# Fewer filling products ahead of the first product, first loads in another order, and each wait made once, where it is first needed

### Which function is being tuned?

```python
def reference(x, ctx_1024, ...):          # x: (4, 512, 128), ctx: (4, 77, 128)
    # L0: y = LN1(x); x += attn(y, y) @ Wo1 + bo1; x += attn(LN2(x), ctx) @ Wo2 + bo2
    #     a, g = split(LN3(x) @ Wff1 + bff1); x += (a * g * sigmoid(1.702 g)) @ Wff2 + bff2
    # L1: x = LN1(x + mha(x, x)); x = LN2(x + mha(x, ctx))
    #     x = LN3(x + relu(x @ w1 + b1) @ w2 + b2)
    # L2: x = LN(x + mha(x, ctx))
    # L3: as L0 with a GELU gate, and q, k, v and the softmax rounded to 8-bit integers
    # attn and mha: softmax(scale * q @ k.T) @ v for each head
    return x
```

### What does the change do?

The numbers of the plan for the arrival of x and of the weights change, the load of `head_of` goes behind the first weights, ScalarE waits for the vectors ahead of its first use of them, and each engine skips a wait for a count that it has already waited for. Of the waits that one step makes, the one expected last is put last. ScalarE's wait for the earlier reader of a slot of probabilities goes; TensorE has done that reading ahead of the score product that ScalarE also waits for. The remaining parts of the diff are more exchanges of two waits of one step, and `Waits` around the queues of TensorE, ScalarE and VectorE, as shown for GpSimd.

```diff
@@ -319,7 +319,7 @@
     "cross_times_v": (1203, 1204, 1223, 1233),
     "cross_moved": (1199, 1232),
     "store": (1280, 1282)}
-X_LOADED, WEIGHTS_LOADED, FIRST_LOADS_ISSUED = (4.9, 5.7), (6.0, 14.3), 5.5
+X_LOADED, WEIGHTS_LOADED, FIRST_LOADS_ISSUED = (3.0, 4.9), (6.9, 15.3), 5.5
 SWITCH = {"spread": "half", "x_score": "rows", "x_score_t": "rows", "int_score": "rows", "score": "half", "score_t": "half", "times_v": "quarter", "x_times_v": "quarter", "int_times_v": "quarter", "cross_times_v": "quarter"}
 SWITCH_TAKES = 0.1
 FIRST_CLEARED, FIRST_BUILT = 10.7, 1.2
@@ -856,6 +856,18 @@
             rows_free[p.turns.index(args)] = done
 
 
+class Waits:
+
+    def __init__(self, engine):
+        self.engine, self.reached = engine, {}
+
+    def wait_ge(self, semaphore, count):
+
+        if self.reached.get(semaphore, 0) < count:
+            self.engine.wait_ge(semaphore, count)
+            self.reached[semaphore] = count
+
+
 class Steps:
 
 
@@ -1047,9 +1059,9 @@
                 sp.dma_start(X[:, 0, :], x_in[:, 0, :]).then_inc(*mark("x_load0", 0, 16))
                 sp.dma_start(center[:, :], center_in).then_inc(*mark("center_load", (), 16))
                 sp.dma_start(V[:, :], v_in).then_inc(vectors_loaded, 16)
-                sp.dma_start(head_of[:, :], head_in).then_inc(*mark("head_of_load", (), 16))
                 sp.dma_start(X[:, 1, :], x_in[:, 1, :]).then_inc(*mark("x_load1", 1, 16))
                 load_weights(0)
+                sp.dma_start(head_of[:, :], head_in).then_inc(*mark("head_of_load", (), 16))
                 sp.wait_ge(*at("select_cleared", ()))
                 for b in range(GROUPS):
                     r = slice(32 * b, 32 * b + 32)
@@ -1072,7 +1084,8 @@
                     sp.wait_ge(*at(f"stored{u}", ()))
 
             @block.gpsimd
-            def _(pool):
+            def _(gpsimd):
+                pool = Waits(gpsimd)
                 nc.gpsimd.memset(mean_w[:, :], 1.0 / DM).then_inc(built, 1)
                 nc.gpsimd.memset(eps[:, :], EPS).then_inc(built, 1)
                 nc.gpsimd.memset(highest[:, :], MAGIC + 255.0).then_inc(built, 1)
...
@@ -1380,8 +1394,7 @@
                         emptied((kind, args))
                         for b in range(GROUPS):
                             pe.wait_ge(*at(f"select_load{b}", ()))
-                        for part, name in enumerate(("hi", "mid", "lo")):
-                            pe.wait_ge(*at(f"{w}_{name}", (a, s)))
+                        pe.wait_ge(*at(f"{w}_lo", (a, s)))
                         for b in range(PAIR):
                             for part in range(PARTS):
                                 for c in range(HALVES):
@@ -1509,15 +1522,16 @@
                         i.then_inc(*mark("int_pv", args))
 
             @block.scalar
-            def _(act):
+            def _(scalar):
+                act = Waits(scalar)
                 nc.scalar.preload_act_table_set("natural_log_exp_and_others")
-                act.wait_ge(vectors_loaded, 16)
                 act.wait_ge(built, 4)
                 for kind, args in p.of("scalar"):
                     if kind == "square":
+                        if args[0] in CENTRED:
+                            act.wait_ge(*at("vectors_centred", ()))
                         act.wait_ge(*at("centered", args))
                         if args[0] in CENTRED:
-                            act.wait_ge(*at("vectors_centred", ()))
                             nc.scalar.activation(mine(SQ, kind, args), half(("center", args)), ACT.Square,
                                                  bias=centred_col(CENTRED[args[0]])).then_inc(*mark("squared", args))
                         else:
@@ -1534,6 +1548,7 @@
                         a, s, w = args
                         act.wait_ge(*at(f"to_{w}", (a, s)))
                         dst, src = parts[:, s, 0 if w == "q" else 5, :], half((f"to_{w}", (a, s)))
+                        act.wait_ge(vectors_loaded, 16)
                         if a in BIASED:
                             nc.scalar.activation(dst, src, ACT.Identity, bias=col(f"{a}.b{w}")).then_inc(
                                 *mark(f"{w}_hi", (a, s)))
@@ -1577,8 +1592,6 @@
                         a, s, e, i = args
                         place = p.place["x_score_t", (a, s, i)][e]
                         act.wait_ge(*at("x_scored_t", (a, s, i)))
-                        if p.place_before["probs", args]:
-                            act.wait_ge(*at(*p.place_before["probs", args]))
                         nc.scalar.activation(P[0:CTX, p.place["probs", args], :].rearrange("p (b q) -> p b q", b=HALVES),
                                              banks[0:CTX, place:place + HALVES, :], ACT.Exp, scale=SCALE[a]).then_inc(
                             *mark("x_exp", args))
@@ -1586,15 +1599,13 @@
                         a = args[0]
                         place = p.place["score_t", args]
                         act.wait_ge(*at("scored_t", args))
-                        if p.place_before["probs", args]:
-                            act.wait_ge(*at(*p.place_before["probs", args]))
                         nc.scalar.activation(P[:, p.place["probs", args], :].rearrange("p (e q) -> p e q", e=PAIR),
                                              banks[:, place:place + PAIR, :], ACT.Exp, scale=SCALE[a]).then_inc(*mark("exp", args))
                     elif kind == "out_copy":
                         a, s, g = args
-                        act.wait_ge(*at(*pv_done(a, s, g)))
                         if a in AFTER_KEPT:
                             act.wait_ge(*at("projected", (AFTER_KEPT[a], s)))
+                        act.wait_ge(*at(*pv_done(a, s, g)))
                         nc.scalar.activation(OS[:, s, g, :], half(("pv_bank", args)), ACT.Copy).then_inc(
                             *mark("out_copied", args))
                     elif kind == "out_reciprocals":
...
@@ -1696,11 +1709,12 @@
                     elif kind == "normalise":
                         n, s = args
                         gain, bias, to = LAYER_NORMS[n]
-                        dve.wait_ge(*at("rstd", args))
                         scaled = mine(H, kind, args)
                         if n in FOLDED_NORMS:
+                            dve.wait_ge(*at("centred_copy", args))
+                        dve.wait_ge(*at("rstd", args))
+                        if n in FOLDED_NORMS:
                             x = mine(X, kind, args)
-                            dve.wait_ge(*at("centred_copy", args))
                             nc.vector.scalar_tensor_tensor(x, scaled, col(gain), mine(RS, kind, args), ALU.mult,
                                                            ALU.mult).then_inc(*mark("norm_scaled", args))
                             dve.wait_ge(*at("norm_scaled", args))
...
@@ -1907,28 +1920,28 @@
 
                         a, s, g = args
                         i, old = group_before(args)
+                        if old:
+                            dve.wait_ge(*at("attn_out" if direct(old[0], old[2]) else "attn_out_pool", old))
                         if direct(a, g):
                             dve.wait_ge(*at(*pv_done(a, s, g)))
                         else:
                             dve.wait_ge(*at("out_copied", args))
-                        if old:
-                            dve.wait_ge(*at("attn_out" if direct(old[0], old[2]) else "attn_out_pool", old))
                         nc.vector.stream_shuffle(SUMS[:, i, :], half(("pv_bank", args)) if direct(a, g) else OS[:, s, g, :],
                                                  SUM_ROWS).then_inc(*mark("out_sums", args))
                     elif kind == "out_scale":
                         a, s, g = args
                         i, _ = group_before(args)
-                        dve.wait_ge(*at("out_reciprocals", args))
                         if a in AFTER_KEPT:
                             dve.wait_ge(*at("projected", (AFTER_KEPT[a], s)))
+                        dve.wait_ge(*at("out_reciprocals", args))
                         nc.vector.tensor_tensor(OS[:, s, g, :], half(("pv_bank", args)), SUMS[:, i, :], ALU.mult).then_inc(
                             *mark("attn_out", args))
                     elif kind == "x_add":
                         a, s = args
-                        dve.wait_ge(*at("projected", args))
                         x = mine(X, kind, args)
                         if a in KEPT:
                             dve.wait_ge(*at("center_read", (NORM_AFTER[a], s)))
+                        dve.wait_ge(*at("projected", args))
                         nc.vector.scalar_tensor_tensor(x, half(("project", args)), col(OUT_BIAS[a]), x, ALU.add,
                                                        ALU.add).then_inc(*mark("x_add", args))
                     elif kind == "gated":
...
```

More of the change, by code:

```diff
@@ L1157, in _ @@
             @block.tensor
-            def _(pe):
+            def _(tensor):
+                pe = Waits(tensor)
```

(27 more changed lines are left out.)

### What does the profiler show before the change?

One profiled execution on the slowest core, in us unless ns is written; L12 is line 12 of the kernel. 1 busy time (PEld: TensorE's weight loads), 2 busy tenths in 40 slices (PEclk: granted clock), 3 DMA queues, 4 the chain that ended last, 5 costly groups with the idle time before them and its releaser, 6 DMA issues.

```text
span 303.6 us, 7618 instructions; the slowest of 8 cores (300.8 to 303.6 us)
## 1 busy us (share of the span) xinstructions
PE 277.4 (91%) x2778; PEld 172.7 (57%) x2778; DVE 226.6 (75%) x495; ACT 226.3 (75%) x424; POOL 65.0 (21%) x111
## 2 busy tenths in 40 slices
PE   8899999999999999999999989898998778979886
PEld 7766433444557775333343557474667455757676
DVE  3779999876566799899968463535548999998754
ACT  3759888978569779688996935655661899997785
POOL 8040101314003100000000600000000559674630
PEclk9979999999999999799999999999999999999999
DMA  6991000000000000000000000000000000000000
GB/s 122 232 299 65 0 3 2 2 0 2 2 2 1 1 2 2 0 2 2 2 0 3 1 2 2 1 2 0 2 0 2 1 2 0 3 2 2 1 2 18
DMA packets 3395, 6.03 MB, mean 20 GB/s; under 512 B 800, under 2 KB 2080, under 8 KB 3360
## 3 DMA queue, kind: packets, MB, share of 16 engines
q1 hardware_dynamic: 3360, 5.54, 6.8%
HBM read 5.41 MB, written 0.13 MB: 18 GB/s over the span
## 4 chain that ended last, share of the span: by engine, by line
PE 58%; DVE 27%; ACT 8%; issue 6%; POOL 0%; DVEq 0%; ACTq 0%; POOLq 0%
PE banks L1429 8%; DVE neg_max L1866 7%; DVE neg_max L1958 5%; PE banks L1316 5%; PE banks L1179 4%; PE banks L1416 4%; PE banks L1348 4%; PE banks L1375 4%; PE banks L1290 4%; PE banks L1307 3%; PE banks L1257 3%; PE banks L1211 3%; PE banks L1202 3%; DVE L0s_terms L1880 2%; PE banks L1389 2%
## 5 line engine op out<-in xcount | busy, mean ns | idle before, releaser
L1866 DVE TENSOR_REDUCE neg_max<-banks 128x2 f32<-128x1024 f32 x64 | 76.2, 1219 | 6.1 <-PE banks L1375 5.6
L1591 ACT ACTIVATE probs<-banks 128x1024 f32<-128x1024 f32 x64 | 63.0, 1022 | 8.9 <-PE banks L1416 8.4
L1179 PE MATMUL banks<-mean_weights 128*128 128x128 f32 x232 | 37.9, 294 | 2.6 <-POOL complement L1079 1.2
L1429 PE MATMUL banks<-probs,v_ones 128*32 128x256 f32 x512 | 38.0, 394 | 0.1
L1179 PEld LDWEIGHTS banks<-mean_weights 128*128 128x128 f32 x232 | 32.5, 200 | 8.9 <-issue 3.0
L1635 ACT ACTIVATE probs<-banks,neg_max_scaled,quant_scalars 128x512 f32<-128x512 f32 x32 | 24.7, 783 | 6.8 <-POOL neg_max_scaled L1147 6.6
L1582 ACT ACTIVATE probs<-banks 77x1024 f32<-77x1024 f32 x24 | 23.5, 1013 | 3.9 <-PE banks L1295 3.9
L1132 POOL TENSOR_TENSOR hidden<-hidden,out_sums 128x256 f32<-128x256 f32 x4 | 2.9, 729 | 96.9 <-ACT out_sums L1606 96.9
L1755 DVE TENSOR_REDUCE neg_max<-banks 128x8 f32<-128x616 f32 x24 | 18.2, 794 | 7.1 <-PE banks L1257 7.1
L1454 PE MATMUL banks<-identity,probs 128*128 128x128 f32 x128 | 19.0, 281 | 4.4 <-POOL probs L1154 2.3
L1154 POOL TENSOR_SCALAR probs<-probs,prob_reciprocals 128x512 f32<-128x512 f32 x32 | 21.8, 692 | 3.9 <-DVE prob_reciprocals L1966 3.8
(11 more groups left out here) (183 smaller groups left out, 578.3 us busy)
## 6 DMA issues: line engine op xcount, KB each, us to landing
weights<-weights_in SPq DMA_DIRECT2D x3, 512.0 KB, 11.6
weights<-weights_in SPq DMA_DIRECT2D x3, 256.0 KB, 8.8
weights<-weights_in SPq DMA_DIRECT2D x1, 704.0 KB, 8.3
weights<-weights_in SPq DMA_DIRECT2D x1, 448.0 KB, 9.6
weights<-weights_in SPq DMA_DIRECT2D x2, 192.0 KB, 7.6
term_rows<-term_rows_in SPq DMA_DIRECT2D x4, 96.0 KB, 4.3
weights<-weights_in SPq DMA_DIRECT2D x1, 320.0 KB, 10.7
x<-x_t SPq DMA_DIRECT2D x2, 128.0 KB, 2.8
```

The source lines that it names most:

```text
L1179: nc.tensor.matmul(banks[:, place, 0:128], mean_w[:, :], mean_w[:, :], start=True, stop=True)
L1429: i = nc.tensor.matmul(half(("pv_bank", (a, s, pair)))[VW * j:VW * j + VW, :], v_tile(a, kt)[:, GROUP * g + j, :], head_probs(args, j), st ...
L1591: nc.scalar.activation(P[:, p.place["probs", args], :].rearrange("p (e q) -> p e q", e=PAIR), banks[:, place:place + PAIR, :], ACT.Exp, sc ...
L1866: nc.vector.tensor_reduce(nmax[:, ATTENTIONS.index(a), s, u, h:h + PAIR], banks[:, place:place + PAIR, :], AX.X, ALU.max, negate=True).the ...
```

### How fast was the old version?

| | |
|---|---|
| time, median of 3 | 304.69 us |
| profiled execution, its own time | 305.42 us |
| its span on the slowest core (core 0) | 303.6 us |
| spans of the 8 cores | 300.8 to 303.6 us |
| TensorE (PE) busy | 277.4 us, 91% of the span |
| VectorE (DVE) / ScalarE (ACT) busy | 226.6 us / 226.3 us, 75% each |
| GpSimd (POOL) busy | 65.0 us, 21% |
| chain that ended last | PE 58%, DVE 27%, ACT 8%, issue 6% |
| first product on x (L1202) | at 5.54 us |
| second weight load (704.0 KB) issued | at 7.27 us |
| DMA busy in 14.7 to 17.0 us | share 0.99, 288 GB/s |

### What was predicted before the run?

The prediction took TensorE to bound the kernel, busy for 277.4 of 303.6 us. Its terms summed as 304.69 - 0.1 - 0.5 - 0.3 = 303.8 us, range 302.4 to 305.0.

### What happened to the run time?

Slower: a run takes 1.3% more time than it did.

The changed kernel takes 309.00 us (median of 4 runs, 308.37 to 309.19), the kernel before, timed beside it, 304.81 us. The ratio is 1.0126, 95% interval 1.0104 to 1.0148: it is 1.3% slower. The quotient of the two medians, 1.0137, lies inside that interval. The ratios leave out one execution of 323.42 us and one of 332.45 us further down, in which one die had a lower granted clock; the medians are of all executions. The profiled execution took 309.19 us, with spans of 303.5 to 307.4 us on the cores; the slowest was core 3 (before: 302.4 us).

What follows compares the result with a forecast made beforehand.

Steps and rivals of the forecast that it cites:

- one wait fewer behind the last event: Handing over between engines, over the whole span: skipped waits were to gain 0.3 to 0.8 us, an estimate.
- The first hold: TensorE's start, 12 filling products (4.35 us): about half as many start the first product on x up to 2.0 us sooner.
- The second hold: Folded biases await the second weight load: about 2.3 us in place of 0.9, leaving 0 to 0.3 us direct gain.
- a dip spared: TensorE's lower clock behind the second weight load costs about 1.6 us; filling the gap may spare 0.3 us on average.
- The way given for the other side: TensorE, idle longer ahead of the second weight load, gets the lower clock twice as long: 1.6 us more, 305.8 us.

### Why was the prediction wrong?

The forecast was 303.8 us, faster, with a range of 302.4 to 305.0; the kernel took 309.00 us against 304.81.

**The main cause, which the forecast had no term for.** The change put the wait for the gate product last of three ahead of the gate's activation on ScalarE. In the traces the wait made first stays with the activation, and the others are made ahead of the table load of 1.28 us that stands before it. So the load, which had run while TensorE made the product, now starts behind it, at four places. With the gate's waits put back alone the changed kernel took 305.54 us in place of 309.00; against the kernel before, timed beside each, the loss fell from 4.19 to 1.24 us. With these waits exchanged alone in the kernel before it took 309.05 us against 304.30. By the traces the exchange itself costs 1.6 us at the first two gates and 2.0 us at the last two, on every core. The Trainium skill, "ScalarE: Activation LUTs", section "Step-by-step: what each stage is for", says that the compiler puts the load right before the activation that needs another set. The traces agree: the loads that the source doesn't ask for stand right ahead of the first activation of each gate. The same page, section "What ACT_TABLE_LOAD costs", gives 1283 ns for the load, as every one here takes, and some 1380 ns more for a drain; here the load starts 0.02 us behind the activation ahead of it and the next activation 0.01 us behind the load, so these rows show no such drain.

**The step that failed: "one wait fewer behind the last event, 0.3 to 0.8 us gained".** It priced each exchange by the wait alone and took it that the wait put last stays with the instruction. It is the wait made first that stays, and at the gate 1.28 us of ScalarE's work stand between the late wait and the activation. The Trainium skill, "Perfetto Trace Analysis", section "Identifying Dependency Chains", says that an instruction that waits on several engines may have EventSemaphore instructions with the further waits put ahead of it. The traces agree, with an EVENT_SEMAPHORE of 0.02 to 0.04 us; at the gates it stands ahead of the table load as well. The other left-out and exchanged waits and the load order, without the gate, do gain: the changed kernel with the plan's old numbers took 306.57 us, 2.40 us over before, where the gate's exchange alone took 4.75 us more. The difference, some 2.3 us gained, is an estimate, since the two may not add; the mean spans of all cores give the same (1.45 us more with the plan's old numbers, 3.70 us more with the exchange). Which of these waits brings it wasn't taken apart.

**The first hold was mis-sized.** The forecast had the first product wait for x alone, start 2.0 us sooner, and 1.4 us of that left at the projections. The product did start at 3.48 us on core 0 in place of 5.38 (the chain before counts it from 5.54, where the filling products end), but on core 3 at 4.91 in place of 6.47 and on core 7 at 4.98 in place of 6.10, because the centering matrix took 3.7 and 3.8 us to land there and TensorE sat idle 1.2 and 1.3 us for it. Of the shift, 0.5 us was left on core 0 at the projections, and cores 3 and 7 came to them 1.0 and 1.66 us later than before: their first product now takes 1.22 us where it took 0.81 and 0.60 us behind 12 filling products, and four filling products, 1.7 us of the chain, stand between the two centering products. TensorE's clock has a part in this: after 5 filling products in place of 12, and the idle time, the trace shows the full clock from 9.80 us on core 3 and 9.69 us on core 7, where it was 6.89 and 5.69, and pairs that take 0.60 to 0.62 us behind that point take 1.06 to 1.22 us ahead of it. The forecast had no term for it.

**The second hold: little of the early start came through, but on seven of eight cores it was not the load that held it.** The forecast was that TensorE would wait some 2.3 us for the second weight load in place of 0.9, and that filling products there might spare part of a dip of its clock. The load took 7.1 to 8.9 us (8.3 us on core 0 before). On core 0 it landed at 16.16 us and the folded bias behind it started at 16.20. On the other cores it had landed at 14.35 to 15.81 us, before TensorE was through with the six filling products (1.6 us) that the plan now puts there. On the two earliest cores, 1 and 4, the folded bias started at 15.47 us, where it had started at 15.58 and 15.96; on core 3 it started at 18.26 us in place of 15.82. The three numbers of filling products ahead of the centering products and the folded bias, put into the kernel before, cost 1.1 us (305.27 against 304.17).

**The clock.** The forecast took 0.3 us for a dip spared. The dip (granted clock 0.70 and 0.50, where 0.50 is the lower level, 1.2 GHz) behind the second load did go on core 0, to 1.00. But in that execution it had stood on core 0 alone, so what it is worth at the end isn't shown. It isn't rare: in the changed kernel with the plan's old numbers, so with no filling products ahead of the folded bias, cores 2 and 4 had it (17.9 to 21.3 and 18.5 to 22.0 us), and they were the slowest two of that execution (305.0 and 305.7 us). The way given for the other side, 305.8 us by a longer low clock there, didn't come about: the time rose without it.

**What stays open.** With the gate's waits put back, 1.24 us remain over before. They are not on all cores: the mean span of all cores is 301.69 us against 301.57, so what the other waits gain is about spent again. One place where it goes stands in the traces: the new numbers of the plan also put three filling products ahead of a product of probabilities and values at some 31 us, and in every run with these numbers each core loses 0.85 to 0.87 us between 30 and 34 us, where it loses 0.06 to 0.07 us with the plan's old numbers and none with the three other numbers alone. No run took these three away, and the banks there changed as well, so it isn't shown that they alone are the cause, nor that they cost as much at the end. As an estimate from these rows, 1.1 and 0.8 us make 1.9 of the 2.43 us that the plan's new numbers cost in the changed kernel (306.57 to 309.00). To take away either of the other two sets from the changed kernel gave nothing back (308.53 and 308.34 us, 4.4 and 4.2 us over the 304.17 beside them), and why is open. So is what the other places do (217 of the plan's 491 places of products and probabilities changed), and why with the gate's waits put back the slowest core had a mean granted clock of 0.978 in three of nine executions, where before it never had less than 0.983.

### What carries over to other kernels?

Where an activation needs another table, look at which instruction holds which wait: the table load should wait for old events alone, and the late event should be waited for by the activation. Here that means making the late wait first in the source, and the idle column of the table loads in the profile tells whether it came out so. Behind each gate the source asks for the load of the other set itself (`preload_act_table_set`); to ask so for the gate's set, ahead of its waits, wasn't tried. Filling products belong where the stream is idle on the latest core, since a core that comes to them late pays for them: the six ahead of the first folded bias take 1.6 us, and on seven of eight cores the second load had landed before they were through. Compare the same step on every core as well as the time, since the slowest core also carries whatever stretch of low clock it happened to have.

### What did the runs show that was not expected?

- The order of the waits of one step, with no wait added or taken away, moved the kernel by 4.75 us (304.30 to 309.05) and every core by 3.6 us.
- A load of 64 KB, the second to be issued, landed after 2.0 us on core 0 and after 3.7 and 3.8 us on cores 3 and 7 in the same execution. It had been as late before (3.7 and 4.1 us on those two), but the twelve filling products ahead of the first product had hidden it.
- The profiled instructions fell from 7618 to 6865 by the waits left out, and yet the matmuls of probabilities times values have 0.0 us of idle time ahead of them where they had 0.1: those waits had cost TensorE 0.1 us at most there.
